# Second cross-attention of a two-layer decoder: four score banks with a wait for each score product, and both halves' weighted sums in one bank

### Which function is being tuned?

```python
def _L1_xattn_ref(x_to, x_from, Wq, bq, Wk, bk, Wv, bv, Wo, bo):
    # H = 16, DH = 8; x_to is (16, 100, 128), x_from is (16, 1444, 128)
    q = jnp.einsum('btf,hfd->bhtd', x_to, Wq) + bq[None, :, None, :]
    k = jnp.einsum('bsf,hfd->bhsd', x_from, Wk) + bk[None, :, None, :]
    v = jnp.einsum('bsf,hfd->bhsd', x_from, Wv) + bv[None, :, None, :]
    scores = jnp.einsum('bhtd,bhsd->bhts', q, k) / jnp.sqrt(jnp.float32(DH))
    attn = jax.nn.softmax(scores, axis=-1)
    out = jnp.einsum('bhts,bhsd->bhtd', attn, v)
    concat = jnp.transpose(out, (0, 2, 1, 3)).reshape(out.shape[0], out.shape[2], H * DH)
    return concat @ Wo.T + bo
```

### Which lines change?

`ring` gets a fourth bank, so that each score product waits only for the exponential that read its bank four products earlier, and each of the two products has its own wait. All eight banks were in use, so `pvb` gives one up: the sums of heads 0 to 7 lie in columns 0 to 199 and those of heads 8 to 15 in columns 256 to 455 of the same bank. The first weigh of a half now waits until the sums of the half before are copied out (before, until those of the same half of the sequence before were).

```diff
     SLOTS = 3
+    RING = 4
+    SUMS = [slice(256 * half, 256 * half + 2 * L) for half in range(2)]
...
-        ring = n.ps("c1_ring", SLOTS)
-        pvb = n.ps("c1_pvb", 2)
+        ring = n.ps("c1_ring", RING)
+        pvb = n.ps("c1_pvb", 1)
         aux = n.ps("c1_aux", SLOTS)
...
-                if not (isinstance(b, int) and b == 0 and s == 0):
-                    pe.wait_ge(s_exp, 2 * (NS * b + s) - 1)
                 for a in range(2):
                     g, i = 2 * half + a, 2 * s + a
-                    t = pe.matmul(ring[0:r, i % SLOTS, 0:4 * L], kstack[u][0:STACK + 1, g, off(c):off(c) + r],
+                    if not (isinstance(b, int) and b == 0 and s < 2):
+                        pe.wait_ge(s_exp, 2 * (NS * b + s) + a + 1 - RING)
+                    t = pe.matmul(ring[0:r, i % RING, 0:4 * L], kstack[u][0:STACK + 1, g, off(c):off(c) + r],
                                   qstack[u][:, 4 * g * L:4 * (g + 1) * L], start=True, stop=True)
                 t.then_inc(s_score, 1)
...
-                if c == 0 and not (isinstance(b, int) and b == 0):
-                    pe.wait_ge(s_take, 2 * b + half - 1)
+                if c == 0 and not (isinstance(b, int) and b == 0 and half == 0):
+                    pe.wait_ge(s_take, 2 * b + half)
                 pe.wait_ge(s_exp, 2 * (NS * b + s + 1))
...
-                    t = pe.matmul(pvb[32 * q:32 * q + 32, half, 0:2 * L],
+                    t = pe.matmul(pvb[32 * q:32 * q + 32, 0, SUMS[half]],
...
-                        act.activation(p[s % 4][0:r, a * 4 * L:(a + 1) * 4 * L], ring[0:r, (2 * s + a) % SLOTS, 0:4 * L],
+                        act.activation(p[s % 4][0:r, a * 4 * L:(a + 1) * 4 * L], ring[0:r, (2 * s + a) % RING, 0:4 * L],
                                        ACT.Exp).then_inc(s_exp, 1)
...
-                dve.tensor_copy(pvs[:, half, :], pvb[:, half, 0:2 * L]).then_inc(s_take, 1)
+                dve.tensor_copy(pvs[:, half, :], pvb[:, 0, SUMS[half]]).then_inc(s_take, 1)
```

### Where does the old version spend its time?

The page is one execution under the profiler, slowest core; times in us unless marked ns, Lnnn a source line. Parts: engine busy times, 40 slices in busy tenths (PEclk is TensorE's granted clock), DMA queues, the critical chain, the costliest instruction groups (busy, mean ns, idle before and its releaser), DMA issues. The chain is left out here.

```text
span 2688.9 us, 43379 instructions
## 1 busy us (share of the span) xinstructions
PE 2544.2 (95%) x13772; PEld 1805.1 (67%) x13772; DVE 1683.0 (63%) x3282; ACT 1346.2 (50%) x2306; POOL 953.8 (35%) x569
## 2 busy tenths in 40 slices
PE   8889999999999999999999979769999999999898
PEld 8767777777777777777777768544454544544676
DVE  5756665666666556666566568876767767674422
ACT  0345544554455445554454456414566565656554
POOL 1035555545554555455555612121121211211111
PEclk6699999999999999999999979868999999999899
DMA  3020000000000000000000000023232322311000
GB/s 97 1 92 23 1 23 23 22 0 23 22 23 0 22 23 22 5 18 22 23 11 0 1 0 1 0 82 102 69 89 55 78 65 68 88 44 34 1 4 9
DMA packets 24810, 86.39 MB, mean 32 GB/s; under 512 B 8233, under 2 KB 10726, under 8 KB 24070
## 3 DMA queue, kind: packets, MB, share of 16 engines
q1 hardware_dynamic: 24250, 84.98, 12.2%
q10 hardware_dynamic: 432, 0.07, 0.0%
HBM read 48.61 MB, written 0.82 MB: 18 GB/s over the span
## 5 line engine op out<-in xcount | busy, mean ns | idle before, releaser
L975 POOL TENSOR_TENSOR acc<-acc,p 120x800 f32<-120x800 f32 (+1 forms) x320 | 607.4, 1898 | 535.9 <-ACT p L913 527.7
L826 PE MATMUL pvb<-p,ctxN 120*128 120x400 f32 (+1 forms) x1536 | 582.2, 501 | 4.2 <-DVE oraw L1065 3.1
L1052 DVE TENSOR_TENSOR p<-ring,krs 120x800 f32<-120x800 f32 (+1 forms) x384 | 378.4, 987 | 267.2 <-PE ring L816 240.3
L892 ACT ACTIVATE sq<-knb 120x512 f32<-120x512 f32 (+1 forms) x368 | 219.9, 597 | 549.1 <-PE knb L748 333.9
L2146 ACT ACTIVATE c_p<-c_ring 120x400 f32<-120x400 f32 (+1 forms) x768 | 344.6, 501 | 270.9 <-PE c_ring L2068 270.9
L913 ACT ACTIVATE p<-p,bias 120x800 f32<-120x800 f32 (+1 forms) x384 | 366.9, 957 | 152.9 <-DVE p L1052 151.6
L826 PEld LDWEIGHTS pvb<-p,ctxN 120*128 120x128 f32 (+1 forms) x1536 | 289.0, 189 | 149.6 <-ACT p L913 4.8
L2258 DVE TENSOR_REDUCE c_mx<-c_aux 128x1 f32<-128x480 f32 (+3 forms) x624 | 358.2, 646 | 3.8 <-PE c_aux L2050 0.9
L814 PE MATMUL ring<-qp_high,ctx_high 128*120 128x400 f32 (+1 forms) x768 | 336.7, 438 | 8.1 <-DVE p L1052 8.1
L2068 PE MATMUL c_ring<-c_qstack,c_kstack 97*120 97x400 f32 (+1 forms) x768 | 251.0, 408 | 24.2 <-ACT c_p L2146 16.8
L816 PE MATMUL ring<-qp_high,ctx_low 128*120 128x400 f32 (+1 forms) x768 | 264.8, 345 | 0.0
(11 more groups left out here) (288 smaller groups left out, 3939.1 us busy)
## 6 DMA issues: line engine op xcount, KB each, us to landing
c_kstack<-c_khigh SPq DMA_DIRECT2D x128, 180.5 KB, 3.8
ctx_in<-in_ctxT SPq DMA_DIRECT2D x16, 722.0 KB, 4.2
c_ctxT<-in_ctxT SPq DMA_DIRECT2D x16, 722.0 KB, 4.1
c_kstack<-c_klow SPq DMA_DIRECT2D x64, 180.5 KB, 3.7
ctxN<-in_ctxN SPq DMA_DIRECT2D x16, 720.0 KB
w_up<-in_w_up SPq DMA_DIRECT2D x2, 2048.0 KB
w_down<-in_w_down SPq DMA_DIRECT2D x1, 2048.0 KB
w_down<-in_w_down SPq DMA_DIRECT2D x1, 1024.0 KB
```

The costliest lines, as they stand in the source:

```text
L826: t = pe.matmul(pvb[:, a, 0:4 * L], ctxN[u][0:rows(c), c, :], p[s % 4][0:rows(c), a * 4 * L:(a + 1) * 4 * L], start=(c == 0), stop=(c == C ...
L975: pool.tensor_tensor(acc[half][0:r, :], acc[half][0:r, :], p[s % 4][0:r, :], ALU.add).then_inc(s_acc, 1)
L1052: dve.tensor_tensor(p[s % 4][0:r, :].rearrange("p (a h l) -> p a h l", a=2, h=4), ring[0:r, 2 * (i % 2):2 * (i % 2) + 2, 0:4 * L].rearrang ...
```

### How fast was the old version?

| | |
|---|---|
| time, median of 3 | 2694.13 us (2689.01 to 2697.79) |
| profiled execution: time, span | 2690.65 us, 2688.9 us |
| granted TensorE clock, whole span | 0.952 |
| second cross-attention, window 1831 to 2491 us | 660.00 us |
| in it: PE, DVE, ACT busy | 632.89, 442.30, 395.71 us |
| in it: granted TensorE clock | 1.00 |
| in it: ACT exponentials idle until PE's scores | 270.9 us, 367 times |
| in it: PE and its weight loads, for scores, idle until ACT's exponentials | 16.8 us, 41 times; 72.6 us, 157 times |

### What happened to the run time?

The changed kernel takes 2666.97 us (2664.31 to 2668.43), against 2693.91 us before (the median of four executions, one more than above): a ratio of 0.99, 95% interval 0.9881 to 0.9918, 27 us less.

What follows compares the result with a forecast made beforehand. TensorE, busy for 96% of the stage, was taken as the bound, so only its real standstills for ScalarE could be won. 9 + 3 + 12 - 2 = 22 us saved gave 2672 us, range 2658 to 2687 us.

Steps and rivals of the forecast that it cites:

- Step 4: Scores waiting for step 3's late exponential in each of 15 sequences: about 0.8 us idle each, 12 us saved.
- The bare steps: Steps 20 to 23 and step 0, at a sequence's end: scores run a step ahead, 0.6 us for 15 sequences, 9 us.
- step 0: A new sequence's first step, counted with steps 20 to 23 in the 0.6 us saved for each of 15 sequences.
- The last sequence: The sequence carrying no units for a next one: about 20 steps like those at a sequence's end, 3 us saved.
- The copy at step 14: The second half's first weigh waits for the copy, 0.5 us later, mostly absorbed by VectorE's queued maxima: 2 us lost.
- Step 2: The other new wait in each sequence: nothing taken off for it.
- The maxima: Steps 6 to 19, where VectorE sets the pace at 0.57 us for each maximum without a gap: nothing won.
- The 660 us: Time the prediction took for the stage, with a sequence about 42 us and TensorE busy for 96% of it.

### Why was the prediction right, and where a term missed?

The kernel became 1% faster, 2693.9 to 2667.0 us, because TensorE no longer stands still for ScalarE in the second cross-attention: that stage fell from 702.5 to 678.6 us, and with separate waits but only three banks the two places of the gain came apart. 2672 us was forecast, from terms that were off in both directions; that they nearly cancel is luck.

- **Step 4, forecast 12 us.** The claim was that a fourth bank frees the score products of step 4 from the exponentials of step 3, which ScalarE starts late behind the narrowing of the keys. That is the main cause. Steps 3 to 6 fell from 8.44 to 7.37 us, 15 x 1.07 = 16 us. With three banks and separate waits alone they fell only to 8.23 us, since the second product still needed step 3's first exponential. The term was too small because it took the idle time ahead of the matmul, 0.78 us; the weight load's, 0.98 us in the same place, was the nearer measure.
- **The bare steps, forecast 9 us; measured 5. This is the step that failed.** The step itself fell as forecast, from 1.22 to 1.03 us, and steps 20 to 23 from 3.66 to 3.20 us. But step 0 was counted as one more such gain, and it lost 0.15 us (1.22 to 1.37): the scores of a new sequence also wait for the row of maxima, which a DMA brings, and with TensorE earlier that wait now comes last. With the row not awaited, the maxima left out, step 0 followed after 1.04 us and the whole kernel took 2660.9 us. Net 15 x (0.46 - 0.15) = 5 us. The DMA was in the trace before, issued at 2037.29 for scores at 2039.78, and the waits before hold two that ended with it, 3.2 us in all; its landing was not weighed.
- **The last sequence, forecast 3 us.** It carries no units and is nearly all bare steps; from its first scores to its last addition it fell from 35.1 to 30.0 us, 5.1 us (2459.53 to 2494.6 and 2438.34 to 2468.3; the 5.7 us from the last turn on take in the end of the sequence before, counted above). Its steps were 1.28 us long before, not 1.22 as in the other sequences, and mostly 1.03 us after, so each gave 0.25 and not 0.15 us.
- **The copy at step 14, forecast 2 us lost.** With the sums in one bank, and nothing else changed, the weigh stood 0.44 us behind the copy, but steps 14 to 20 grew only from 9.78 to 9.92 us, as VectorE sets the pace there: its sixteen maxima behind the copy took 9.37 us before and 9.52 us with the whole change, so the stall reached it as 0.15 us; 15 x 0.15 = 2 us. Step 2, where no loss was forecast, shows none: steps 0 to 3 stay at 6.24 us.
- **The maxima, forecast unchanged.** Steps 6 to 14 take 12.66 us in both.

The terms add up to 16 + 5 + 5 - 2 = 24 us, against 23.9 us of the stage. The rest of the measured 27 us, some 2.4 us in the profiled pair, lies ahead of the stage in untouched code and is scatter: against 13 further executions of the kernel before, 2691.9 us, the gain is 24.9 us. The 660 us that the forecast took for the stage were the window that it read; the whole stage took 702.5 us before. No term was worked out from the 660.

How the change's two ideas share the gain: with three banks and a wait for each product the kernel took 2677.0 us, against 2691.9 us for the kernel before beside it, 12.3 us of the stage; with four banks and one wait for both products 2667.5 us, the same as with separate waits. So the separate waits are worth half of the gain with three banks and nothing with four.

Why the new wait came with the shared bank: the Trainium skill, "PSUM — Partial Sum Buffer", section "PSUM bank collisions raise a hardware error", says to guard PSUM by bank and 32-partition quadrant, in the simple version by bank, and not by address, as two engines at once in one quadrant of a bank collide even at different columns. No run here shows it, as none took that wait away; what it costs is the 0.15 us above.

Where the loss at step 0 comes from: the DMA was nearly in time. The wait for it ended 2.05 us after its issue, and without that wait the scores started 2.04 us after it. But TensorE's sequencer, which takes the waits one after the other (2030.67, 2030.77 and 2030.87), then passed two more, long met, and the scores started 0.3 us later, at 2030.99. In the last sequence, where the wait for the row stands on the weight load itself, step 0 followed after 1.04 us and nothing was lost. A kernel with the row's wait put behind the others was not run.

On the row's DMA, 6.5 KB: from its issue to the end of the wait for it passed 2.05 us (2028.62 to 2030.67), and to the scores that carry the wait in the last sequence 2.04 us (2436.30 to 2438.34). The Trainium skill, "DMA: Bandwidth & Descriptors", section "Anatomy of one DMA — SWDGE (gpsimd) path", puts the fixed part of one DMA at about 2.0 us, fitted on DMAs issued from GpSimd; this trace, with SyncE's, lies close to it.

### What carries over to other kernels?

When an engine waits for the oldest buffers of a ring, list for each product which earlier reader it waits for: splitting a shared wait can be worth half a buffer's gain for nothing, and a further bank pays where a reader is held up by other work. Before a wait is counted as gained, look for the next semaphore at the same place, here a DMA that was just in time with two met waits in line behind it, and size what it leaves. Where another engine sets the pace, a new short wait on the first one can cost a fraction of its length, here 0.15 of 0.5 us.

### What did the runs show of the hardware that was not expected?

- TensorE's recorded busy time holds more than its work: over the whole stage it was 666.4 us before and 653.4 us after for the same 5,232 matmuls, the mean granted clock being 0.98 in both. So of the 23.9 us won only 10.9 had stood in the record as idle (36.1 us before, 25.2 after), and the idle share was no measure of what was to be had. With the sums in one bank and nothing else changed, the busy time fell too, to 662.0 us, though the stage grew by 1.8 us.
- A wait for several semaphores was put down to the wrong engine: 0.26 us at step 0 stood as ScalarE's, and went away when the DMA was no longer awaited.
- Waits that have long been met take time when they stand behind one that has not: behind the wait for the row TensorE's sequencer took 0.3 us (2030.67 to 2030.99) for two more and the start of the scores. Without the wait for the row the same two were passed ahead of time and step 0 came 0.33 us sooner.
